# Row maxima computed one tile further ahead in a fused attention kernel

## What was changed

The five max tiles of a step are now numbers 1 to 4 of the group two steps ahead and number 0 of the group after that; the first step computes one tile more, at its start. The last max tile of a step comes behind the last two score tiles. POOL splits the maxima after the first of its four masks, no longer after the third. On the queue, the scratch writes of a step are issued in the next step, behind its loads, and a store follows the loads of the next batch's first step.

```diff
+MAX_LEAD = 1
...
+        def ahead(g, place):
+            return divmod(M_TILES * (g + 2) + MAX_LEAD + place, M_TILES)
...
             def step(b, g):                                   # SyncE
                 if not isinstance(b, int) or b > 0 or g > 0:
                     load_aug(b, g + 3)
+                if isinstance(b, int) and 0 < NG * b + g < len(LAST_WRITES):
+                    write_last_parts(*LAST_WRITES[NG * b + g - 1:NG * b + g + 1])
+                if g == 0 and (not isinstance(b, int) or 3 <= b <= B):
+                    store(b - 3)
...
-                if isinstance(b, int) and NG * b + g < len(LAST_WRITES) - 1:
-                    write_last_parts(*LAST_WRITES[NG * b + g:NG * b + g + 2])
-                if g == 3 and (not isinstance(b, int) or 2 <= b < B):
-                    store(b - 2)
...
                 for j, after in ((0, 4), (3, 8), (1, 8), (2, 10)):   # POOL
-                    if j == 2 and exists(b, g + 2):
+                    if j == 3 and exists(b, g + 2):
                         shift_parts(b, g + 2)
...
             def step(b, g):                                   # VectorE
+                if not later and b == 0 and g == 0:
+                    for t in range(MAX_LEAD):
+                        row_max(b, 2, t)
                 for t in range(M_TILES):
-                    if exists(b, g + 2):
-                        row_max(b, g + 2, t)
+                    top_g, top_t = ahead(g, t)
+                    if exists(b, top_g):
+                        row_max(b, top_g, top_t)
...
             def step(b, g):                                   # TensorE
-                max_tile(b, g + 2, 0)
+                if first:
+                    for t in range(MAX_LEAD):
+                        max_tile(b, 2, t)
+                else:
+                    max_tile(b, *ahead(g, 0))
                 exp_tile(b, g, 0)
...
                 if first:
                     down_last(LAST_DOWN[0])
                     pe.wait_ge(turned, 2 * B)
-                max_tile(b, g + 2, 1)
+                    max_tile(b, *ahead(g, 0))
+                max_tile(b, *ahead(g, 1))
...
                 exp_tile(b, g, 3)
-                max_tile(b, g + 2, 2)
+                max_tile(b, *ahead(g, 2))
                 exp_tile(b, g, 4)
                 exp_tile(b, g, 5)
-                max_tile(b, g + 2, 3)
+                max_tile(b, *ahead(g, 3))
                 exp_tile(b, g, 6)
...
                 exp_tile(b, g, 7)
-                max_tile(b, g + 2, 4)
                 exp_tile(b, g, 8)
                 exp_tile(b, g, 9)
+                max_tile(b, *ahead(g, 4))
                 values(b, g - 1, 1)
                 values(b, g - 1, 3)
```

## The program it belongs to

```python
xn = layernorm(x)                                  # x: 8 x 512 x 128
Q, K, V = split(xn @ w_qkv)                        # 16 heads of 8
Q, K = rope(Q), rope(K)
a = softmax(where(causal, Q @ K.T * 8**-0.5, -1e6))
s = (a @ V).reshape(B, S, 128) @ w_proj + b_proj
h = silu(xn @ (w_gate / 127).T) * (xn @ (w_up / 127).T)
g = silu(h @ (w_down / 127).T)
out = x + s * g
```

## Where the time went without the edit

| | |
|---|---|
| median of 3 runs | 318.86 us (318.56 to 318.97) |
| the profiled execution's own time | 318.96 us |
| its span in the profile | 316.9 us |
| TensorE matmul busy | 305.2 us (96%) |
| VectorE busy | 269.2 us (85%) |
| ScalarE busy | 249.7 us (79%) |
| POOL busy | 192.5 us (61%) |
| granted TensorE clock | 0.999 of full speed |

### Profiler output for the unedited kernel

How to read it: one execution, slowest core, us unless ns; L and a number is a source line. 1 busy time by engine, 2 the same in 40 slices (tenths; PEclk the granted TensorE clock), 3 DMA queues, 4 the chain that set the end, 5 groups by cost and what they waited for, 6 DMA issues and landing times.

```text
span 316.9 us, 10650 instructions
## 1 busy us (share of the span) xinstructions
PE 305.2 (96%) x3463; PEld 163.7 (52%) x3463; DVE 269.2 (85%) x385; ACT 249.7 (79%) x503; POOL 192.5 (61%) x369
## 2 busy tenths in 40 slices
PE   5999999999899999999999999999999999999995
PEld 5576567376374645444555445545544545445332
DVE  4989858688887999999999989999999999999314
ACT  2677874555445799999899898999999989999962
POOL 6313462445621289988856865875685685595682
PEclk9999999999999999999999999999999999999999
DMA  7910678617521634553664573464255353351122
GB/s 208 257 36 0 166 181 252 162 39 200 150 51 44 163 100 116 158 131 102 184 162 96 173 204 92 108 183 119 57 151 147 80 152 94 106 164 54 43 68 68
DMA packets 39042, 39.78 MB, mean 126 GB/s; under 512 B 6966, under 2 KB 28902, under 8 KB 39014
## 3 DMA queue, kind: packets, MB, share of 16 engines
q1 hardware_dynamic: 38870, 39.35, 46.8%
q10 hardware_dynamic: 144, 0.07, 0.1%
HBM read 20.43 MB, written 18.58 MB: 123 GB/s over the span
## 4 chain that ended last, share of the span: by engine, by line
PE 81%; DVE 5%; SPq 5%; issue 3%; DMA 3%; ACT 2%; POOL 1%; POOLq 0%; DVEq 0%
PE o_ps L1146 23%; PE bank L1100 13%; PE m_ps L1123 12%; PE m_ps L1119 6%; PE bank L1044 5%; PE m_ps L1063 4%; PE m_ps L1070 4%; SPq L331 2%; PE m_ps L1080 2%; PE o_ps L1070 2%; PE m_ps L1078 2%; PE bank L1087 2%; PE bank L1063 2%; PE bank L1170 2%; DMA QK<-scratch 1%
## 5 line engine op out<-in xcount | busy, mean ns | idle before, releaser
L754 ACT ACTIVATE PT<-bank 128x512 f32<-128x512 f32 x320 | 167.2, 602 | 12.4 <-PE bank L1100 10.7
L519 POOL TENSOR_SCALAR_AFFINE_SELECT PT<-PT 128x512 f32<-128x512 f32 x128 | 79.2, 634 | 41.2 <-ACT PT L754 41.2
L1100 PE MATMUL bank<-QK 51*128 51x384 bf16 (+3 forms) x512 | 97.2, 298 | 1.2 <-ACT PT L754 0.7
L1146 PE MATMUL o_ps<-PT,Vb 128*32 128x512 f32 (+3 forms) x1024 | 88.4, 441 | 0.2 <-issue 0.2
L866 DVE TENSOR_REDUCE rmax<-m_ps 128x2 f32<-128x1024 f32 x64 | 75.6, 1220 | 6.2 <-PE m_ps L1123 5.6
L1123 PE MATMUL m_ps<-QK 48*128 48x384 bf16 (+3 forms) x512 | 75.3, 296 | 0.0
L868 DVE TENSOR_REDUCE rmax<-m_ps 128x2 f32<-128x768 f32 x64 | 61.0, 954 | 5.2 <-PE m_ps L1123 4.7
L1100 PEld LDWEIGHTS bank<-QK 51*128 51x128 bf16 x512 | 39.4, 94 | 36.7 <-ACT PT L754 24.7
L1119 PE MATMUL m_ps<-fall,pick 64*128 64x128 bf16 (+1 forms) x640 | 56.2, 208 | 1.6 <-DVE rmax L866 0.8
L471 POOL TENSOR_TENSOR parts<-rest,parts 128x1024 bf16<-128x1024 f32 (+1 forms) x8 | 19.8, 2472 | 35.2 <-ACT parts L670 35.2
L1119 PEld LDWEIGHTS m_ps<-fall,pick 64*128 64x128 bf16 x640 | 28.3, 94 | 24.2 <-issue 9.4
(11 more groups left out here) (125 smaller groups left out, 387.6 us busy)
## 6 DMA issues: line engine op xcount, KB each, us to landing
QK<-scratch SPq DMA_DIRECT2D x64, 192.0 KB, 3.7
stage<-ropc SPq DMA_DIRECT2D x14, 256.0 KB, 2.0
scratch<-parts SPq DMA_DIRECT2D x8, 384.0 KB, 3.9
scratch<-parts SPq DMA_DIRECT2D x16, 192.0 KB, 3.8
scratch<-parts SPq DMA_DIRECT2D x24, 128.0 KB, 2.5
scratch<-parts SPq DMA_DIRECT2D x8, 256.0 KB, 3.6
FT<-stage SPq DMA_DIRECT2D x7, 256.0 KB, 3.6
SU<-rstage SPq DMA_DIRECT2D x7, 256.0 KB, 3.3
```

The costliest lines, as they stand in the source:

```text
L519: nc.gpsimd.affine_select(out=blk, in_=blk, compare_op=ALU.is_ge, fill=0.0, base=0, pattern=[[0, GH], [1, P]], channel_multiplier=-1).then ...
L754: nc.scalar.activation(dst, src, ACT.Exp, scale=SCALE).then_inc(exp_done, 1)
L1100: last = nc.tensor.matmul(at("exp", g, k)[:, col:col + S - P * j], KA[at_row:at_row + rows, g, h // 2, P * j:P * (j + 1)], QA[at_row:at_ro ...
L1146: last = nc.tensor.matmul(bank[O_BANK][32 * c:32 * c + 32, P * j:S], Vb[:, j, half, c, gl, :], PT[:, gg % 2, c, KEY_COL[j]:KEY_COL[j] + S ...
```

## Forecast, written ahead of the run

The prediction took VectorE, busy 22.95 to 23.19 us of each 24, as nearest to its limit. It summed -1.8 (line 866), -2.0 (line 868) and +1.2 (end) to -2.6 us: 316.3 us, range 313.2 to 319.0.

## Measured

Run time went up by 0.86%.

The changed kernel takes 321.29 us (median of 4 runs, 320.96 to 321.60) against 318.71 us before (317.82 to 318.97): a ratio of 1.0086, 95% interval 1.0063 to 1.0109. It is slower by 2.6 us. The span of the profiled execution goes from 316.9 to 319.0 us.

What follows compares the result with a forecast made beforehand.

Steps and rivals of the forecast that it cites:

- the moved tile as a gain: Start of a step, line 866: last max tile behind the last two scores shortens VectorE's 5.6 us idle, about -1.8 us.
- The earlier split: Before line 868: splitting ahead of three masks readies the split earlier, returning about half of VectorE's 4.7 us idle, -2.0 us.
- The queue: Write and store go behind the load, which leaves about 1.3 us sooner, paying for its being needed one tile earlier.
- the strongest rival that the prediction named, late loads: Late loads stall TensorE before value pieces some 0.3 us in half of 32 steps: 320.5 us; slower overall given 0.17.
- The end: After VectorE's last reduction: four scores instead of two behind the last max tile, two 602 ns exponentials, about +1.2 us.
- Busy time as a ceiling: Attention loop: VectorE is nearest its limit, so the change can return about the 4% in which it idles.

## Looking back

### Why the prediction was wrong

**The direction and the main cause.** The forecast was 316.3 us, faster; the kernel takes 321.29 us, slower by 2.6 us. The main cause is the last max tile behind the last two scores: moved alone in the kernel before, it makes 321.55 us of 318.59, a ratio of 1.0093 (1.0076 to 1.0110). In the changed kernel with its lead of one tile set to zero, it makes 321.69 of 318.57.

**The step that failed: the moved tile as a gain.** The prediction took it that VectorE, 96% busy, waits at the start of a step because the last scores and the value pieces separate two max tiles, and that bringing these closer would return 1.8 us, at no cost on TensorE. It left out what the tile did in its old place. Scores (ten in a step, 0 to 9) run through a ring of three banks that ScalarE frees at one exponential of 602 ns each. Between score 7 and scores 8 and 9 the max tile, which needs no such bank, gave TensorE work while a bank came free. Behind them it stands and waits with score 9: with the tile moved alone, that score waits for a bank 22 times between 100 and 295 us, 4.5 us in all, where no such wait over 0.15 us is found before, and in the whole change 23 times, 5.1 us. From score 7 to the last value pieces a late step takes 0.13 us more with the tile moved alone and 0.09 us more in the whole change, and the rest of the step is as long as before, within 0.01 us. Per batch of four steps that is 25.69 us against 25.27, and over the 29 steps 2.09 us.

The wait that the prediction wanted shorter did become so: VectorE's idle time that ends with the first tile of a step (line 866 before, 872 after) fell from 5.6 to 3.6 us, 2.0 us where 1.8 was forecast. It did not come off the time: the chain of work that ended last, by the page of the profile, lies on VectorE for 5% of the span before and after, and on TensorE for 81% and 86%. VectorE's busy time rose instead, from 269.2 to 271.8 us with the same 385 instructions. In the records before, two of its reductions start 0.33 us apart (253.86 and 254.19 us), and the first, 0.41 us long, still ends beside the second; after, the same two start 0.45 us apart (266.89 and 267.34 us) and do not overlap.

**The earlier split: right that the wait goes, wrong that it pays 2.0 us.** The wait of the transpose for the split, 10.5 us before, is gone. The prediction credited about half of VectorE's 4.7 us of idle time before line 868; half would be 2.35 us, and its sum has 2.0. That idle time fell to 3.0 us, but again the time did not follow. TensorE's stretch from the first value pieces over the transpose to the next score is 1.04 us late in the loop, before and after: the wait was hidden there whole, not in its greater part. With the split back behind the third mask the changed kernel takes 322.04 us against 321.29, with runs that touch and the same 25.69 us for a late batch. And without the lead nothing is left even of the shorter wait: with the split and the queue's order alone the time is 318.57 us against 318.62, and the transpose still waits 10.4 us.

**The queue: expected to pay for the lead, and it does not everywhere.** The load was forecast to leave 1.3 us sooner once the write and the store stand behind it, and in that step it does. With the split and the queue alone, the 1.4 us that the list put down to these loads before are gone from it, but the time stays at 318.57 us. And in other steps the loads stand behind the moves of the staged values and sums, which the change leaves ahead of them. With the last max tile back in its place and the lead kept, TensorE waits 2.6 us in three stops for loads of Q and K, the longest 1.31 us, in a profiled run of 319.72 us; the median is 320.45 us, where it is 318.57 without the lead. So the strongest rival that the prediction named, late loads, is a real cost beside the lead, but not the one that made the change slow: in the change itself that wait is 0.4 us, once. That the rival's 320.5 us lie near the measured 321.29 is luck. (Its own 0.3 us in 16 steps are 4.8 us, which with the other terms of the sum would give 321.1.)

**The end: right, size a little off.** From the last reduction of tile 4 to the last addition it takes 22.49 us against 21.58, 0.91 us more; 1.2 us was predicted. With the lead set to zero it is 21.61 us, so this is the lead's. The sum had no term for the start, where the same earlier place of that tile brings its first mark in the attention steps 0.52 us forward.

**Busy time as a ceiling.** TensorE's 24.00 of 24 us was called modelled, and that holds. The Trainium skill, page "Perfetto Trace Analysis", section "Tensor Engine Instruction (MATMUL, LD_WEIGHTS)", says that the profiler estimates a matmul's end from the size of the instruction. The trace agrees: in the changed kernel the stretch from 244 to 268 us shows 23.98 of 24 busy, though score 9's weight load at 262.78 us had waited 0.25 us for ScalarE. But from VectorE's 4% of idle time it does not follow that filling it is what an earlier tile does. VectorE shows 22.96 to 23.20 us of 24 after as well, while a batch takes 0.42 us longer.

**What stays open.** With the lead, the split and the tile in its old place, a batch late in the loop takes 25.07 us, 0.20 us less than before. Whether that can be kept by issuing the loads ahead of those moves was not tried. The spread of that kernel's runs, 318.71 to 321.73 us, is not explained: the late loads are seen in its one profiled run, of 319.72 us. Its five runs above 320 us show a mean granted TensorE clock of 0.992 to 0.995, its four below 320 us 0.997 to 1.000; which of the two, time or clock, follows from the other is not shown.

### What to carry to other kernels

Before moving a piece of work in an in-order stream, ask which wait it fills where it stands: work that needs nothing from the slow consumer can be worth most between the instructions that do, here a max tile between scores that need ScalarE's banks. An idle time in a list is worth only what lies on the path that sets the step: measure the step itself, from an instruction to the same one a step later. Look at the waits of the instructions it leaves behind, not only at those of the one it is meant to feed. A lead of one tile moves every input of that tile forward as well, so the load must be checked against all that its queue can be waiting on, in every kind of step.

### What was not expected

The changes do not add up: the moved tile costs 3.1 us without the lead (321.69 - 318.57) and 0.8 us with it (321.29 - 320.45), and with it the kernel whose tile stands early has late loads of Q and K, 2.6 us of waits in its profiled run; whether they make up the whole difference is not shown. And an earlier place among POOL's masks brought the split no earlier result as long as its input, the last reduction, came no sooner: without the lead, the transpose's wait for it was 10.4 us against 10.5.
